# Transformer layer with routed experts, float32: PSUM banks of two small products and the place of two ScalarE jobs

### What does this kernel compute?

```python
def reference(x, txt, ...):                      # x (16,3,112,112), txt (16,128,192), float32
    h = concat([cls, patchify(x) @ W + b], 1)    # 49 patches and a class row
    h = concat([h, txt], 1)                      # (16, 178, 192)
    h = h + attn(layernorm(h))                   # 12 heads of 16, softmax(q k^T), output projection
    h = h + experts(layernorm(h))                # 8 experts, 192 -> 768 -> 192, the best 2 of 8 for each token
    return h
# router inside experts: logits = x @ router_w^T + biases
#                        + 0.02 * normalize(x @ probe_w^T) @ normalize(router_emb)^T
```

### What was edited?

Router scores go to `pR`, columns 256 on, instead of `pV`; the third part of the query-key projection goes to `pV` instead of `pX` and runs in unit 8 instead of 9. On ScalarE, the normalization that makes `xn` moves from unit 11 to unit 7, the copies to `xn2T` from unit 0 of the next step to the end of the step, ahead of the copies to `o_raw`, and the third `qk_hi` from unit 10 to 9. The waits follow the banks.

```diff
+        def p_route(): return pR[0:HT, 256:256 + 2 * RC]
+        def p_project(i): return pX[:, i * T:(i + 1) * T] if i < 2 else pV[:, 0:T]
...
 # TensorE, project(i)
                     if i == 2:
-                        pe.wait_ge(qk_lo_ok, 3 * f + 2)
+                        pe.wait_ge(v_ok, n(f))
+                        if on(r1):
+                            pe.wait_ge(h2_ok, n(r1))
-                    o = pX[:, (i % 2) * T:(i % 2 + 1) * T]
+                    o = p_project(i)
...
 # TensorE, project_v(0)
-                        if on(r0):
-                            pe.wait_ge(rt_cp, n(r0))
-                        elif on(r1) and r1:
-                            pe.wait_ge(h2_ok, r1)
                         if on(g):
-                            pe.wait_ge(v_ok, n(g))
+                            pe.wait_ge(qk_lo_ok, 3 * n(g))
+                        if s >= 7:
+                            pe.wait_ge(rank_ok, (s - 1) // 2 - 2)
...
 # TensorE, units
                     if on(bk) and u:
+                        if u == 9 and on(r0):
+                            pe.wait_ge(rt_cp, n(r0))
                         values(u - 1)
                     if u == 0 and on(f):
                         pe.wait_ge(xn_ok, n(f))
                         if on(r0):
                             pe.wait_ge(x2T_ok, n(r0))
-                        elif on(g):
-                            pe.wait_ge(qk_lo_ok, 3 * n(g))
+                        if on(g):
+                            pe.wait_ge(qk_lo_ok, 3 * g + 2)
                         transpose_rows(xn).then_inc(xT_ps, 1)
                     if u == 1 and on(r0):
                         pe.wait_ge(x2T_ok, n(r0))
-                        if s >= 7:
-                            pe.wait_ge(rank_ok, (s - 1) // 2 - 2)
+                        pe.wait_ge(o_cp, 2 * n(r0 + 1 if r0 + 1 < B else r0))
                         for a_ in range(2):
-                            dst = pV[0:HT, 384 + a_ * RC:384 + (a_ + 1) * RC]
+                            dst = p_route()[:, a_ * RC:(a_ + 1) * RC]
...
-                    if u in (6, 7) and on(f):
+                    if u in (6, 7, 8) and on(f):
                         project(u - 6)
...
-                    if u == 9 and on(f):
-                        project(2)
...
                     if u == 11 and on(r1):
                         pe.wait_ge(xn2_ok, n(r1))
                         if on(f):
-                            pe.wait_ge(qk_lo_ok, 3 * n(f))
+                            pe.wait_ge(qk_lo_ok, 3 * f + 2)
                         transpose_rows(xn2[:, r1 % 2]).then_inc(x2T_ps, 1)
...
 # ScalarE
-                    if u == 0 and on(r0):
-                        act.wait_ge(x2T_ps, n(r0))
-                        if r0:
-                            act.wait_ge(rt_ps, n(r0, 1))
-                        sc.copy(xn2T[:, 0, :], pX[:, 0:T])
-                        sc.copy(xn2T[0:CT, 1, :], pX[0:CT, T:2 * T]).then_inc(x2T_ok, 1)
...
-                    if u in (8, 10) and on(f):
+                    if u in (8, 9) and on(f):
                         act.wait_ge(qk_ps, 3 * f + (2 if u == 8 else 3))
...
-                    if u == 11 and on(pr):
+                    if u == 7 and on(pr):
                         act.wait_ge(ln1_pow, n(pr))
...
+                if on(r1):
+                    act.wait_ge(x2T_ps, n(r1))
+                    if r1:
+                        act.wait_ge(rt_ps, n(r1, 1))
+                    sc.copy(xn2T[:, 0, :], pX[:, 0:T])
+                    sc.copy(xn2T[0:CT, 1, :], pX[0:CT, T:2 * T]).then_inc(x2T_ok, 1)
                 if on(bk):
                     act.wait_ge(pv_ok[(UNITS - 1) % UR], un(bk, UNITS - 1))
...
 # VectorE
-                    if u == 10 and on(f):
+                    if u == 9 and on(f):
                         low_part(2)
```

More of the change, by code:

```diff
@@ L654, in step @@
                             pe.wait_ge(v_ok, n(f))
-                        elif on(r0):
-                            pe.wait_ge(rt_cp, n(r0))
+                        else:
+                            pe.wait_ge(rank_ok, (s - 1) // 2 - 2)
                         for a_ in range(2):
@@ L679, in step @@
                         pe.wait_ge(cum_ok, 4 * k)
-                        if on(r1):
+                        if on(f):
+                            pe.wait_ge(qk_lo_ok, 3 * n(f))
+                        elif on(r1):
                             pe.wait_ge(h2_ok, n(r1))
-                        elif on(r0):
-                            pe.wait_ge(rt_cp, n(r0))
                         mm(p_rank(), kon[0:HT, K_TRI:K_TRI + HT], hot[:, 0, :, :], start=True, stop=False)
@@ L850, in step @@
                         for i in ((0, 1) if u == 8 else (2,)):
-                            sc.activation(qk_hi[:, i, :], pX[:, (i % 2) * T:(i % 2 + 1) * T], ACT.Identity,
+                            sc.activation(qk_hi[:, i, :], p_project(i), ACT.Identity,
                                           bias=bqk[:, i:i + 1]).then_inc(qk_hi_ok, 1)
@@ L1097, in low_part @@
                         dve.wait_ge(qk_in[(f - 1) % NBUF], 16 * QK_DMAS * turns(f - 1, NBUF))
-                    v.scalar_tensor_tensor(qk_lo[:, i, :], pX[:, (i % 2) * T:(i % 2 + 1) * T], bqk[:, i:i + 1],
+                    v.scalar_tensor_tensor(qk_lo[:, i, :], p_project(i), bqk[:, i:i + 1],
                                            qk_hi[:, i, :].bitcast(F32), ALU.add, ALU.subtract).then_inc(qk_lo_ok, 1)
@@ L1118, in step @@
                         sl = slice(2 * (r0 % 2), 2 * (r0 % 2) + 2)
-                        v.tensor_copy(rt[:, sl, :], pV[0:HT, 384:384 + 2 * RC].rearrange("p (a r) -> p a r", a=2)).then_inc(rt_cp, 1)
+                        v.tensor_copy(rt[:, sl, :], p_route().rearrange("p (a r) -> p a r", a=2)).then_inc(rt_cp, 1)
                     if u == 1 and on(r1):
```

### What does the profiler show before the change?

How to read it: one execution, slowest core, us unless ns; L and a number is a source line. 1 busy time by engine, 2 the same in 40 slices (tenths; PEclk the granted TensorE clock), 3 DMA queues, 4 the chain that set the end, 5 groups by cost and what they waited for, 6 DMA issues and landing times.

```text
span 837.5 us, 14149 instructions
## 1 busy us (share of the span) xinstructions
PE 721.5 (86%) x3997; PEld 531.2 (63%) x3998; DVE 415.3 (50%) x1210; ACT 256.8 (31%) x703; POOL 254.7 (30%) x333
## 2 busy tenths in 40 slices
PE   1826699899999989999999974599999999999993
PEld 1826466666666666666655653477777777777772
DVE  0442555577666767767565545043344433344431
ACT  1202233244443334443233320032223323223320
POOL 4011212225335161443506242122222222222222
PEclk9965857667777667787665785799999999999997
DMA  9322835656366673655665010212222222222221
GB/s 266 93 82 62 197 73 161 117 144 130 79 155 135 174 140 98 145 120 138 133 161 93 22 39 14 76 24 40 33 38 38 36 35 38 34 37 38 38 33 15
DMA packets 73676, 73.73 MB, mean 88 GB/s; under 512 B 10148, under 2 KB 64126, under 8 KB 73574
## 3 DMA queue, kind: packets, MB, share of 16 engines
q1 hardware_dynamic: 53404, 52.66, 24.2%
q0 software_dynamic: 18848, 19.66, 15.8%
q10 hardware_dynamic: 1376, 0.82, 0.5%
HBM read 45.48 MB, written 16.55 MB: 74 GB/s over the span
## 4 chain that ended last, share of the span: by engine, by line
PE 75%; DVE 7%; DMA 5%; issue 5%; ACT 4%; SPq 2%; POOL 1%; ACTq 0%; DVEq 0%; POOLq 0%
PE pV L736 11%; PE pQ L572 8%; PE pV L659 7%; PE pS L712 5%; PE pS L540 5%; PE pS L713 5%; PE pT L554 4%; PE pT L713 3%; PE pT L712 3%; PE pQ L727 2%; PE pR L727 2%; PE pT L514 2%; DMA stage_s<-in_L_attn_w_qkv 1%; PE pX L583 1%; ACT qk_hi L851 1%
## 5 line engine op out<-in xcount | busy, mean ns | idle before, releaser
L826 ACT ACTIVATE probs<-pT 89x356 f32<-89x356 f32 x192 | 88.9, 463 | 231.6 <-PE pT L554 231.4
L1090 DVE TENSOR_REDUCE mx<-pS 89x2 f32<-89x356 f32 x192 | 97.1, 519 | 106.0 <-PE pS L540 104.6
L1377 POOL DMA_INDIRECT out_rows<-work,xs x52 | 80.2, 1542 | 220.2 <-DVE work L1267 184.3
L1252 DVE TENSOR_TENSOR vboth<-stage_s 128x512 f32<-128x512 f32 x104 | 53.4, 556 | 171.1 <-ACT stage_s L897 171.1
L736 PE MATMUL pV<-experts,work 128*128 x624 | 110.2, 327 | 0.9 <-DVE work L1258 0.9
L736 PEld LDWEIGHTS pV<-experts,work 128*128 128x128 f32 x624 | 100.2, 190 | 1.3 <-issue 1.1
L540 PE MATMUL pS<-kdiag,qpack 96*89 96x356 f32 x192 | 88.3, 461 | 2.5 <-DVE mx L1090 2.1
L554 PEld LDWEIGHTS pT<-qpack,kdiag 98*89 98x89 f32 x384 | 75.0, 208 | 19.4 <-issue 10.3
L572 PE MATMUL pQ<-probs,vboth 89*32 89x178 f32 x512 | 86.8, 430 | 0.4 <-ACT probs L826 0.4
L554 PE MATMUL pT<-qpack,kdiag 98*89 98x178 f32 x384 | 81.9, 304 | 5.3 <-DMA qpack<-mT 5.3
L1321 POOL DMA_INDIRECT slots<-slot_rows,rowi x64 | 60.9, 952 | 35.6 <-DVE slot_rows L1211 18.9
(11 more groups left out here) (226 smaller groups left out, 1313.1 us busy)
## 6 DMA issues: line engine op xcount, KB each, us to landing
xs<-slots SPq DMA_DIRECT2D x52, 97.0 KB, 1.9
experts<-in_L_ffn_w_fast SPq DMA_DIRECT2D x8, 576.0 KB
stage_s<-in_L_ffn_w_slow SPq DMA_DIRECT2D x8, 576.0 KB, 7.9
experts<-in_L_ffn_h_fast POOLq DMA_DIRECT2D x8, 576.0 KB, 11.9
qpack<-qk_hi SPq DMA_DIRECT2D x32, 133.5 KB
kdiag<-qk_hi SPq DMA_DIRECT2D x64, 66.8 KB
experts<-in_L_ffn_w_fast SPq DMA_DIRECT2D x8, 384.0 KB
stage_s<-in_L_ffn_w_slow SPq DMA_DIRECT2D x8, 384.0 KB, 5.9
```

The costliest lines, as they stand in the source:

```text
L826: sc.activation(probs[:, u % 2].rearrange("p h t -> p (h t)"), pT[u % 2][0:HT, 0:2 * T], ACT.Exp).then_inc(ex_ok[u % UR], 1)
L1090: v.tensor_reduce(mx[:, :, pp, a], pS[u % 2][0:HT, 0:2 * T].rearrange("p (h t) -> p h t", h=2), AX.X, ALU.max).then_inc(mx_ok[u % UR], 1)
L1252: v.tensor_tensor(hid[par][:, cols], r_, r_, ALU.mult).then_inc(hid_ok, 1)
L1377: g.indirect_dma_start(out, bass.IndirectOffsetOnAxis(ap=xs[r][:, C + 1:C + 2].bitcast(U32), axis=0), ygate[r % 2], None, compute_op=ALU.a ...
```

### What were the times without the change?

| what | value |
|---|---|
| median of 3 runs | 838.93 us (838.84 to 840.74) |
| the profiled execution: its own time, its span | 839.58 us, 837.5 us |
| TensorE (PE) busy | 721.5 us, 86% |
| VectorE (DVE) busy | 415.3 us, 50% |
| ScalarE (ACT) busy | 256.8 us, 31% |
| GpSimd (POOL) busy | 254.7 us, 30% |
| mean granted TensorE clock | 0.812 of full speed |
| granted clock, 530 to 834 us (experts' stage) | 0.98 |

### What did the forecast say?

TensorE was taken as the nearly always busy engine, with holes around the boundary between steps. Gains of 10.0 + 3.7 + 1 less 2.5 made about 12 us, giving 827 us, range 805 to 841.

### Faster or slower?

The changed kernel takes 842.05 us (median of 20 runs, 836.29 to 850.22), the kernel before 838.37 us in the runs beside it (20 runs, 827.03 to 842.71). The ratio is 1.01, 95% interval 1.0063 to 1.0136. It is taken over fast runs alone, those no more than 1.5% above the fastest of their kernel, and is larger than the quotient of the two medians, which is 1.004. Over all 20 runs of each, the means are 836.12 and 842.65 us, 0.8% apart, so it is slower by each of the three measures. The profiled executions span 837.5 us before and 838.3 us after, so they show the kind of loss and not its full size.

What follows compares the result with a forecast made beforehand.

Steps and rivals of the forecast that it cites:

- So 1 us of it stays: Third projection no longer waits for low parts, 4.4 us; ScalarE takes most back through later exponentials, 1 us gain stays.
- the 4.4 us of waits for the low parts: TensorE's waits before the third projection, 4.4 us, expected to go, with 1 us of that kept as gain.
- The waits for the `xn2T` copies (10.0 us): Unit 0's transpose of `xn` waits for ScalarE to empty pX, 11 waits; nearly all 10 us gained.
- the low part ahead of the `xn2` transposes (3.7 us): Transposes of `xn2` no longer wait for the third low part; another 3.7 us gained.
- GpSimd's power holds back `xn` in unit 7, 2.5 us: In steps with scatters ScalarE stalls about 0.45 us for GpSimd's power, some six steps; 2.5 us lost.
- The strongest way to slower: GpSimd's scatters make ScalarE wait 2 to 3 us every second step, clock falls earlier: about 845 us; slower overall 0.16.
- The clock counts for nothing in the sum: TensorE's clock may stay high longer if holes shrink enough, making the gain twice as large or more; counted as nothing.
- my 12 us: Forecast total gain of the change: 10.0 + 3.7 + 1 - 2.5 = about 12 us.

Runs made afterwards that it cites:

- the first experiments: Maxima not waited for in changed kernel (808.93 us) and kernel before (834.37); changed kernel with third projection back in unit 9 (821.22), `xn` back in unit 11 (842.62).

### Why was the prediction wrong?

I forecast 827 us, 805 to 841; the measured time is 842.05 us, slower where I had given faster a chance of 0.74. The main cause: the change moves the third query-key projection from unit 9, behind the transpose of the score maxima, to unit 8, ahead of it. The next step's first transposed score product then waits for the two small DMAs that bring the maxima: 9.6 us in 7 waits from 120 to 450 us, where the kernel before had none. With that wait alone taken out, the changed kernel took 808.93 us; with the projection alone put back into unit 9, 821.22 us; with the projection alone moved in the kernel before, 853.96 us; with the maxima made one unit earlier and the projection left in unit 8, 813.45 us.

- **"So 1 us of it stays": what moving the third projection gains.** This is the step that failed. I weighed the 4.4 us of waits for the low parts, which the move takes out, against ScalarE's exponentials, which it holds up, and left 1 us of gain. In the changed kernel the move measured a loss of 20.8 us (842.05 us with it, 821.22 us without), and alone in the kernel before it made it 2.8% slower (853.96 us). ScalarE took back even more than the 4.4 us: 7.1 us of waits for exponentials. What I put at nothing is the chain that starts at the transpose of the maxima. It had about 0.4 us of slack, an estimate from one step's rows. The change as a whole took 0.8 us out of what stands between the transpose and the next step's first product (3.82 to 3.03 us). The move in particular made the third low part ready sooner, so that the large transfers of queries and keys were issued 0.1 us after the maxima and not 1.5 us after, and with that the landing of the maxima went from 1.7 to 2.8 us or more in the steps that wait. With the projection put back that stretch was as short, 2.98 us, but the maxima landed in 1.7 us and their reader waited only 0.28 us in the step looked at. The Trainium skill, in "DMA: Bandwidth & Descriptors", section "Anatomy of one DMA — SWDGE (gpsimd) path", gives a DMA of GpSimd's a fixed cost of about 2.0 us whatever its size. The trace agrees only roughly: the 4.2 KB transfers of the maxima had a median of 1.8 us from issue to landing, 1.6 us at the least, and 2.75 us for the one on the chain.
- **The waits for the `xn2T` copies (10.0 us) and for the low part ahead of the `xn2` transposes (3.7 us), counted nearly whole.** This held. Both waits vanished. With the projection alone put back, the rest of the change brought the kernel to 821.22 us, 2.0% below the kernel before, where these terms and the next give 11 us of gain. How much of that is these waits themselves and how much the clock was not measured.
- **GpSimd's power holds back `xn` in unit 7, 2.5 us.** This did not happen. From 122 to 482 us ScalarE waited 0.6 us once for it, and with `xn` back in unit 11 the kernel took 842.62 us, the same time. The strongest way to slower that I named, the chain of scatters, was the wrong one for the same reason. That its 845 us lies near the measured time is luck.
- **The clock counts for nothing in the sum.** I had named it as open, with a gain "twice as large or more" if the holes shrink enough. In the change as it stands it hardly moved: 0.71 before and 0.70 after from 122 to 482 us, with 14 falls in each, since one kind of hole took the place of another. It is most of what was missed: the projection put back took 3.8 us off the listed waits and 20.8 us off the time, with the mean clock of the span up from 0.807 to 0.838, and with the wait for the maxima out the listed waits stayed at 22 us and the time fell by 33 us. The Trainium skill, in "TensorE: Matmul & The Clock Gate", section "HAM oscillation — how this bites in real kernels", describes a kernel in which each wait for a DMA between bursts of matmuls throws the clock back. The trace agrees in part: stretches at full clock last 10.2 or 13.7 us in the steps of the changed kernel from 140 to 440 us, and up to about 31 us with the projection put back; but in the kernel before the clock fell at every step's end as well, and there TensorE waited for ScalarE and VectorE and not for a DMA.
- **The idea of the change was right.** With the maxima neither waited for nor read in both kernels, the change was worth 25.4 us, 834.37 to 808.93 us, twice my 12 us.

What stays open: what decides whether the clock stays up through a step's end. With the projection put back, windows of 4 us with 3.29 and 2.96 us of work kept full clock and one with 2.57 us was followed by the lower one; these are single cases and no rule. Nor do the profiled executions, 0.8 us apart in their spans and with the same total of listed waits, show where the loss of 1.0% against the kernel before lies. The experiments show what the moved projection costs, not how that total divides. And that the large transfers lengthen the landing rests on when the two were issued, not on a run that moved them alone.

### What carries over to other kernels?

Before a job is moved forward in a busy engine's order, look at two things. The first is what it stood over: find the chain over other engines and DMAs that starts just before it and ends in the next iteration, and compare its length with what is left behind its start. The second is what it sets free: here the projection's result, ready sooner, sent large transfers off beside the small DMA at the end of that chain. A wait that vanishes is a gain only if the next thing that its engine needs is there already. Compare like steps with like: here steps with and without routing differ by 0.7 to 0.9 us in this stretch. The mend was to start the chain earlier (813.45 us) or to leave the projection in its place (821.22 us).

### What did the runs show that I had not expected?

- A wait can cost a multiple of its length. Taking out the wait for the maxima in the changed kernel, 16.9 us in all from 60 to 535 us, took 33.1 us off (842.05 to 808.93 us); the mean clock went from 0.807 to 0.848.
- From 120 to 450 us the waits for the DMA, 1.2 to 1.6 us each, came only at the end of steps that route no pair of batches, which is every second step once the routing runs. In the steps in which a pair of batches is routed, the first product comes 3.9 us after the transpose of the maxima and not 3.0, since the rank products stand between, and VectorE is late with the third low part, so that the large transfers start 0.8 us after the maxima and not 0.1.
- The kernel before scatters between 827.03 and 842.71 us over 20 runs. In the 19 runs of it beside the first experiments, the six fastest had a mean clock of 0.823 to 0.838 and the others 0.808 to 0.824. Three runs are a poor yardstick for such a kernel; why the same program keeps its clock in one run and not in another is not shown.
